# Splitting the eighth piece of the cross-attention keys on GpSimd

**Trace summary.** One profiled execution on the slowest core, in us unless ns is written; L12 is line 12 of the kernel. 1 busy time (PEld: TensorE's weight loads), 2 busy tenths in 40 slices (PEclk: granted clock), 3 DMA queues, 4 the chain that ended last, 5 costly groups with the idle time before them and its releaser, 6 DMA issues.

```text
span 932.4 us, 15399 instructions
## 1 busy us (share of the span) xinstructions
PE 853.3 (92%) x5897; PEld 198.4 (21%) x5897; DVE 774.1 (83%) x1022; ACT 816.4 (88%) x906; POOL 89.4 (10%) x154
## 2 busy tenths in 40 slices
PE   6898889999999999999899989999999999999996
PEld 3622111112111111111112211111111111113442
DVE  6988767593899999999977599999989999963866
ACT  3688879999999999999999999999999999992322
POOL 4812030000000000000000000000000000000000
PEclk9989989999999999999999999999999999999999
DMA  7843242631312323232301112322333232403050
GB/s 256 125 115 98 54 121 75 221 131 55 92 64 65 104 63 106 73 102 68 107 20 57 57 59 89 90 82 82 93 86 92 77 99 66 155 2 96 0 125 22
DMA packets 25963, 82.57 MB, mean 89 GB/s; under 512 B 7656, under 2 KB 12120, under 8 KB 23788
## 3 DMA queue, kind: packets, MB, share of 16 engines
q0 software_dynamic: 10512, 45.23, 17.2%
q1 hardware_dynamic: 14366, 32.89, 12.7%
q10 hardware_dynamic: 1008, 3.41, 1.0%
HBM read 68.36 MB, written 11.38 MB: 86 GB/s over the span
## 4 chain that ended last, share of the span: by engine, by line
PE 44%; ACT 26%; DVE 16%; issue 10%; DMA 2%; POOL 1%; SPq 0%; ACTq 0%; DVEq 0%; POOLq 0%
ACT ring L343 25%; PE ps L315 18%; PE ps L286 15%; PE ps L1195 5%; DVE lane L359 2%; PE ps L1209 2%; DVE region_q L350 2%; DMA region_q<-sscr_self 1%; DVE bound_queries L359 1%; DVE ring L370 1%; DVE lane L357 1%; POOL region_q L552 1%; PE ps L435 1%; DVE region_q L354 1%; DVE region_q L353 1%
## 5 line engine op out<-in xcount | busy, mean ns | idle before, releaser
L343 ACT ACTIVATE ring<-ps 128x1024 f32<-128x1024 f32 (+1 forms) x838 | 771.7, 1050 | 24.0 <-PE ps L286 22.6
L315 PE MATMUL ps<-ring,vx_cross 128*9 128x512 f32 x3032 | 397.9, 597 | 0.6 <-ACT ring L343 0.5
L286 PE MATMUL ps<-region_q,region_k 52*128 52x512 bf16 x1632 | 291.5, 386 | 44.0 <-ACT ring L343 14.9
L286 PEld LDWEIGHTS ps<-region_q,region_k 52*128 52x128 bf16 x1632 | 69.7, 93 | 465.9 <-ACT ring L343 416.4
L359 DVE SCALAR_TENSOR_TENSOR lane<-lane,region_q 128x1024 f32<-128x1024 f32 x117 | 143.3, 1225 | 4.0
L350 DVE TENSOR_SCALAR region_q<-ps 128x1024 int32<-128x1024 f32 x58 | 70.9, 1222 | 38.5 <-PE ps L286 38.4
L359 DVE SCALAR_TENSOR_TENSOR bound_queries<-bound_queries,region_q 128x1024 f32<-128x1024 f32 x57 | 69.8, 1225 | 2.0
L1290 ACT ACTIVATE ring<-ps 128x512 f32<-128x512 f32 (+1 forms) x28 | 16.7, 597 | 61.8 <-PE ps L1195 61.7
L315 PEld LDWEIGHTS ps<-ring,vx_cross 128*9 128x9 f32 x3032 | 45.2, 88 | 105.9 <-issue 81.0
L1195 PE MATMUL ps<-xT,region_m 128*128 128x512 f32 (+1 forms) x112 | 54.3, 611 | 2.1 <-issue 2.1
L315 PE MATMUL ps<-ring,vx_self 128*9 128x512 f32 (+3 forms) x384 | 42.2, 528 | 10.0 <-DVE ring L370 6.3
(11 more groups left out here) (204 smaller groups left out, 534.1 us busy)
## 6 DMA issues: line engine op xcount, KB each, us to landing
kst_self<-in_mask POOLq DMA_DIRECT2D x32, 400.5 KB, 4.6
yn<-in_mask POOLq DMA_DIRECT2D x24, 400.5 KB, 4.7
region_k<-kscr_cross SPq DMA_DIRECT2D x30, 306.0 KB
region_k<-kscr_cross SPq DMA_DIRECT2D x30, 204.0 KB
kscr_cross<-region_k POOLq DMA_DIRECT2D x24, 204.0 KB, 3.3
kTscr<-region_m POOLq DMA_DIRECT2D x1, 3264.0 KB, 12.1
region_m<-in_mask POOLq DMA_DIRECT2D x1, 3202.0 KB, 19.3
yn<-in_mask POOLq DMA_DIRECT2D x8, 398.5 KB, 4.3
```

The costliest lines, as they stand in the source:

```text
L286: last = pe.matmul(ps[:, 2 * (k % SLOTS) + a, at:at + m], key_stack(n, step.unit, step.pair, rows, kt), qs[rows, step.pair, q0:q0 + m], st ...
L315: ins = pe.matmul(ps[row:row + VW, pl.banks[step.unit], q0 - step.x * BANK:BANK], held, weights, start=kt == 0 if pl.causal else k == firs ...
L343: act.activation(out, banks, ACT.Exp).then_inc(sem(n + "_exped"), 1)
```

**Timings so far.**

| what | value |
|---|---|
| median of 3 runs | 933.02 us (930.99 to 934.38) |
| the profiled execution's own time | 934.18 us |
| its span in the profile | 932.4 us |
| PE busy | 853.3 us (92%) |
| ACT busy | 816.4 us (88%) |
| DVE busy | 774.1 us (83%) |
| POOL busy | 89.4 us (10%) |
| 118 to 134 us: PE, ACT, DVE busy, of 16; granted clock | 12.41, 11.66, 13.05; 0.79 |
| 134 to 150 us: PE, ACT, DVE busy, of 16; granted clock | 14.93, 15.78, 12.32; 1.00 |

**Computes.**

```python
def _L0_xattn_ref(query, key, value, mask, Wq, bq, Wk, bk, Wv, bv, Wo, bo):
    q = _split_heads(query @ Wq.T + bq)
    k = _split_heads(key @ Wk.T + bk)
    v = _split_heads(value @ Wv.T + bv)
    scores = jnp.einsum('bhqd,bhkd->bhqk', q, k) / jnp.sqrt(jnp.float32(DEPTH))
    scores = scores + mask * jnp.float32(-1000000000.0)
    weights = jax.nn.softmax(scores, axis=-1)
    ctx = jnp.einsum('bhqk,bhkd->bhqd', weights, v)
    ctx = ctx.transpose(0, 2, 1, 3).reshape(query.shape[0], -1, D_MODEL)
    return ctx @ Wo.T + bo
x = _layernorm(x + _L0_attn_ref(x, ...), axis=-1)
x = _layernorm(x + _L0_xattn_ref(x, ctx_1024, ctx_1024, mask, ...), axis=-1)
x = _layernorm(x + _L0_ffn_ref(x, ...), axis=-1)
```

**Change tried.** GpSimd does the four operations on the eighth piece, in the same buffer (that of the odd pieces) but with a scratch for the remainder in the tile `yn`. It does them after it has issued the stores of the sixth piece and before it waits for the seventh piece's split and issues its stores. It waits for the keys, for the range check of the first half (which frees `yn`) and for the stores of the sixth piece. VectorE's four operations are taken out.

```diff
+            def split_last():
+                p = PAIRS - 1
+                src, tmp = kT_cross[:, p * PIECE:LP], yn[:, :, :].rearrange("p t c -> p (t c)")[:, 0:PIECE]
+                parts = [kp[:, (3 * (p % 2) + j) * PIECE:(3 * (p % 2) + j + 1) * PIECE] for j in range(3)]
+                pool.wait_ge(sem("k_evicted"), len(CH))
+                pool.wait_ge(sem("cross_ranged"), 2)
+                pool.wait_ge(sem(f"k_stored{p % 2}"), 48 * (p // 2))
+                pool.tensor_copy(parts[0], src).then_inc(sem("last_split"), 1)
+                pool.wait_ge(sem("last_split"), 1)
+                pool.tensor_tensor(tmp, src, parts[0], ALU.subtract).then_inc(sem("last_split"), 1)
+                pool.wait_ge(sem("last_split"), 2)
+                pool.tensor_copy(parts[1], tmp).then_inc(sem("last_split"), 1)
+                pool.wait_ge(sem("last_split"), 3)
+                pool.tensor_tensor(parts[2], tmp, parts[1], ALU.subtract).then_inc(sem("last_split"), 1)
+
             for p in range(PAIRS):
-                pool.wait_ge(sem("k_split"), p + 1)
+                if p == PAIRS - 2:
+                    split_last()
+                if p < PAIRS - 1:
+                    pool.wait_ge(sem("k_split"), p + 1)
+                else:
+                    pool.wait_ge(sem("last_split"), 4)
                 for part in range(3):
...
             for i in range(4):
                 split_keys(6, i)
             evict(dve, SELF, 7)
-            for i in range(4):
-                split_keys(7, i)
             dve.wait_ge(sem("self_q_stored"), 48)
```

**Forecast.** ScalarE's exponentials, fed by TensorE's scores, were taken to set the pace. The late key load, issued 4.0 us later, was to bring 3.4 us of stall, plus 1 us for a lower clock: 937.5 us, range 935 to 942.

**After the run.** The edit cost 0.55% of the run time.

| | before | after |
|---|---|---|
| median | 933.45 us (930.99 to 935.13, 6 runs) | 938.06 us (936.73 to 939.03, 6 runs) |
| ratio, 95% interval | | 1.0055 (1.0041 to 1.0070) |
| profiled execution: time, span | 934.18, 932.4 us | 936.73, 934.9 us |

The account below looks back on a forecast made before the run.

Parts of the forecast that it names:

- VectorE's relief brings nothing: Eighth key piece: removing VectorE's four operations, 3.29 us, gains nothing, as its next work waits for a score until 137.16 us.
- GpSimd's price: Eighth key piece's split on GpSimd: two copies and two subtractions take 4 to 9 us, likeliest 6.
- The issue of the late load: Load of cross-attention's first pair's other 26 key tiles: issued at 142.4 us instead of 138.39, 4.0 us later.
- The stall: TensorE's first late key tile in cross-attention: 3.4 us of stall reach ScalarE, which can't catch up at 99% busy.
- The lower clock: After the stall in cross-attention: the stall may lower the granted clock, adding 1 us.
- The way to no slowdown: GpSimd's split within VectorE's 3.3 us: late load only 1.3 us later, about 934 us; within 0.3% given 22%.

**Why the prediction was right.**

The prediction gave 937.5 us, 4.5 us slower; measured were 938.06 us, 4.6 us slower than the 933.45 us of the kernel before. The main cause is the one it named: the second part of the cross-attention's first key stack is loaded 4.5 us later, because the eighth piece is split later and the seventh piece's stores wait behind that. TensorE stands at the first tile of that load, and ScalarE with it. That this stall is the cost, and not GpSimd's arithmetic as such, the trace of a further kernel shows: with GpSimd's split kept but the first six tiles of that load fetched separately and early, ScalarE ran 45 us without a gap, where it had stood 4.62 us. All offsets below are counted from VectorE's eviction (its copying out of the sums) of the last self-attention unit in the same trace, which takes out what differs earlier. "Lost to the next eviction" is the growth of the way to the first cross-attention eviction.

| kernel | late load issued later by | its first tile later by | lost to the next eviction |
|---|---|---|---|
| VectorE splits, stores of the seventh piece held back | 2.23 us | 1.61 us | 1.93 us |
| GpSimd splits after the seventh piece's stores | 2.69 us | 2.11 us | 3.34 us |
| the change as made | 4.46 us | 3.86 us | 4.98 us |
| the same, with the four operations done twice | 10.69 us | 10.23 us | 11.21 us |

The tile comes later by the delay less 0.6 us, within 0.15 us in all four: 0.6 us is the slack there was in the trace before (the load had landed at 147.10 us and TensorE came to it at 147.69). TensorE did not wait for it there, though the trace names the load: the idle time of 0.86 us stands in front of the pairs of tiles before it too, put down to ScalarE.

**That VectorE's relief brings nothing** held. Its four operations were followed by an idle time of 3.59 us, which became 7.18 us, and its next operation still waited for TensorE's scores.

**GpSimd's price** was put at 6 us for the four operations and was 5.4: 0.86 us for a copy of 816 columns, 1.73 for a subtraction. The bounds of 4 to 9 us were added up loosely: two copies at 1.6 us and two subtractions at twice that make 9.6. For a two-input add the Trainium skill, "GPSIMD Engine Reference", section 3.1, states 4497 ns for 2048 columns. Scaled to 816 columns this gives an estimate of 1.8 us, and the trace agrees with 1.73.

**The issue of the late load** was put 4.0 us later; it was 4.2 us later in span time and 4.46 by the offset. Here two misses cancelled, which is luck: the arithmetic was 0.6 us cheaper than said, but the last of six stores in a row needed 4.15 us to land where 3.4 had been taken, and the six took 3.41 us to issue instead of 3.2. With the order alone changed and VectorE splitting, the load was 2.23 us late; with the order put right and GpSimd splitting, 2.69 us. So the order of the stores makes two fifths to a half of the delay, and the rest is GpSimd's arithmetic.

**The stall** was put at 3.4 us. The first late tile came 3.86 us later, and TensorE stood 4.33 us: it was ready for the tile 18.8 us after the eviction, 0.5 us sooner than in the trace before, where the granted clock from 128 to 136 us was 0.65 instead of 0.79. So the slack of 0.6 us is that of one execution. In the trace of the kernel with the separately fetched tiles the clock was 1.00 there, and TensorE was ready after 17.9 us. The kernel before had its load landed after 18.7, so by an estimate from these two it would itself stand 0.8 us at such a clock; no trace of it shows that.

**The lower clock** behind the stall was put at 1 us: 4.98 less 3.86 leaves 1.1 us, and the granted clock was 0.81 from 150 to 168 us where it was 1.00 before. TensorE's value matmuls right behind the stall took 1.90 us for eight against 1.05. The same remainder was 0.3 us after a stand of 2.0 us, 1.2 us after one of 2.7 and 1.0 us after one of 10.8, so from 2.7 us on this term didn't grow with the stall.

**The way to no slowdown**, GpSimd as fast as VectorE's 3.3 us, did not come about, and it was priced too low. The run closest to it left the four operations with VectorE and only held the stores back. There the load came 2.23 us later instead of the 1.3 that the prediction gave this case, and the kernel took 935.86 us against 931.96, 3.9 us more (1.4 to 6.1), where a rise of 1 us had been given.

**What the prediction didn't see** are two things which the change as made doesn't pay for, but its repairs do. First, overlap with VectorE. With a buffer of its own and an earlier start, so that GpSimd splits beside VectorE's masking and splitting, the kernel took 937.74 us (931.96 before): three VectorE operations grew by 3.1 us together, on the path of TensorE; the other 2.7 us of the rise aren't accounted for. The change as made escapes this only since its wait for the buffer moves GpSimd's work into VectorE's idle time. Second, a deadline behind the first. With tiles 25 to 30 loaded separately the stall at tile 25 vanished, and the kernel took 934.90 us, against 933.23 us for the same loads with VectorE's split (the intervals of the two overlap). TensorE now waited 2.47 us for the next pair's keys, whose load starts only after the late one has landed and which had at least 2.1 us of slack before (landed by 168.53 us, first used at 170.68).

Left open: the medians alone don't separate the change as made from the one with the stores first (1.0055 and 1.0046, with overlapping intervals); that share rests on the traces. With the stores first, and with the order alone changed, the medians rose by 4.6 and 3.9 us while the traces show 3.3 and 1.9, and why stays open. How the clock comes to be low in one execution and not in another at the same place wasn't tried.

**What to carry to other kernels.**

Before work is moved to an idle engine, ask what else that engine does in its list: here it was the one that issues the stores, and holding those back alone delayed the load by 2.2 us, the slower arithmetic alone by 2.7. A load that lands 0.6 us ahead of its use has no room for a handover, however idle the giver becomes. And a buffer that is shared by turns decides when the moved work can start; a buffer of its own lets it start sooner, but possibly right beside the engine that it disturbs.

**What the runs showed of the hardware.**

- GpSimd and VectorE slowed each other when both worked on SBUF, the on-chip memory. A VectorE subtraction of 816 columns, 1.01 us alone, took 2.42 us and ended 0.9 us after GpSimd's own subtraction (started at 122.69 us, 1.95 us long) had ended; a 0.69 us masking took 1.73 us and ended 0.55 us after GpSimd's. That looks like waiting for the other to finish rather than like sharing. The Trainium skill, "SBUF — State Buffer", section "Who interferes with whom", describes such an exclusive lock on the port pair that the two share, held for a whole instruction; these rows agree. GpSimd's copy beside it took 1.21 us against 0.86 alone.
- Three stores of 204 KB had all landed 3.4 us after the last was issued, six in a row 4.15 us after it (4.10 us with VectorE's split and the stores held back).
- A load of one pair's whole key stack, issued by SyncE in six parts within 3.8 us, took some 21 us to land (from 147.10 us to at most 168.53 us in the kernel before), at a mean of 65 GB/s for all transfers from 150 to 168 us; that length is what makes the second deadline.
